# A third PSUM bank for attention scores, one bank for the turned P, and weight magnitudes in unused score columns

### What does this kernel compute?

```python
# x: 8 x 100 x 1024; ctx: 8 x 722 x 256, of which the causal mask leaves the first 100 rows; 16 heads of 64
def attn(q, kv_in):
    qp = q @ Wq.T
    k, v = split(kv_in @ Wkv.T)
    scores = qh @ kh.T / sqrt(64)
    scores = where(causal, scores, finfo.min)
    return (softmax(scores) @ vh) @ Wout.T

def ffn(x):                      # bitlinear: int8 rows of x, ternary weights
    h = bitlinear(x, w1)         # 1024 -> 4096
    return bitlinear(gelu(h), w2)

x = x + tanh(g_xattn) * attn(layernorm(x), ctx)
x = x + tanh(g_ffn) * ffn(layernorm(x))
```

### What was edited?

The scores get a third bank: groups use banks 3, 4 and 6 in turn, and a pair of groups waits for the exponentials up to the first group of the pair before. The turned P keeps bank 5 alone, so each transpose waits for the copy of the one before. `least` gets four slots. At each slot VectorE takes the minima of the new scores before, not after, the reciprocals of the last group's sums. The magnitude products of jobs 2 and up are no longer units of the rotating banks: they are issued in front of the scores, as two 64-column products added up in the last 64 columns of a score bank, two slots (Wq) or three slots (Wout) after the maxima were taken; a mask operation on the result follows. The scaling and the split of a job move with that: `scale` comes one slot later for Wq and two for Wout, the halves of Wout one slot later.

```diff
-        peaks_b = region_d[:, 0:P // 2].bitcast(BF16)
+        peaks_b = region_d[:, 0:3 * P // 2].bitcast(BF16).rearrange("p (r m) -> p r m", r=3)
...
+        peaks_at = {}
         for s, job in job_slot.items():
-            units = slot_units.get(s + 1, [])
-            lead = [u for u in units[:1] if u[1] == "K"]
-            slot_units[s + 1] = lead + [(job, "M", 0)] + units[len(lead):]
+            peaks_at.setdefault(s + (2 if job < KC else 3), []).append(job)
...
-        ORDER = [0, 1] + [job_slot[t] for t in sorted(job_slot)]
+        ORDER = [0, 1] + [job for s in sorted(peaks_at) for job in peaks_at[s]]
...
+        def peak_diag(job):
+            return peaks_b[:, 0 if job < KC else 1 + job % 2]
+        def score_bank(g):
+            return bank[(3, 4, 6)[g % 3]]
+        def peak_out(job, s):
+            return score_bank(s + job // KC)[:, 512 - P // 2:]
...
                 # ScalarE, exponentials
-                        last = nc.scalar.activation(sm[:, s % NSM, b, :], bank[3 + s % 2][0:S, b * S:(b + 1) * S],
-                                                    ACT.Exp, bias=least[:, s % 2, b:b + 1], scale=-1.0,
+                        last = nc.scalar.activation(sm[:, s % NSM, b, :], score_bank(s)[0:S, b * S:(b + 1) * S],
+                                                    ACT.Exp, bias=least[:, s % 4, b:b + 1], scale=-1.0,
...
-                    nc.scalar.copy(pT[:, g % 2, :], bank[5 + g % 2][0:S, 0:HALF]).then_inc(pT_out, 1)
+                    nc.scalar.copy(pT[:, g % 2, :], bank[5][0:S, 0:HALF]).then_inc(pT_out, 1)
...
-                if s - 2 in job_slot:
-                    split_hi(job_slot[s - 2])
+                for job in peaks_at.get(s, []):
+                    split_hi(job)
...
+            def peak(job, s):
+                dve.wait_ge(scores_done, s + 1 + job // KC)
+                link(nc.vector.tensor_reduce(wg[:, job:job + 1], peak_out(job, s), AX.X, ALU.max))
             def scale(job):
-                find_peak((job, "M", 0), job, 1)
                 g = wg[:, job:job + 1]
+                if job < 2:
+                    find_peak((job, "M", 0), job, 1)
+                else:
+                    link(nc.vector.tensor_scalar(g.bitcast(I32), g.bitcast(I32), EXPONENT, None, ALU.bitwise_and))
...
             for s in range(NGROUP):
+                for job in peaks_at.get(s, []):
+                    peak(job, s)
+                for g in (s, s + 1) if s % 2 == 0 else ():
+                    dve.wait_ge(scores_done, g + 1)
+                    nc.vector.tensor_reduce(least[:, g % 4, :],
+                                            score_bank(g)[0:S, 0:HALF].rearrange("p (b k) -> p b k", b=HB),
+                                            AX.X, ALU.min).then_inc(min_done, 1)
                 if s:
                     invert_sums(s - 1)
-                for g in (s, s + 1) if s % 2 == 0 else ():
-                    dve.wait_ge(scores_done, g + 1)
-                    nc.vector.tensor_reduce(least[:, g % 2, :],
...
-                if s - 1 in job_slot:
-                    scale(job_slot[s - 1])
+                for job in peaks_at.get(s, []):
+                    scale(job)
...
-                if s - 3 in job_slot:
-                    split_lo(job_slot[s - 3])
+                for job in peaks_at.get(s - 1, []):
+                    split_lo(job)
...
                 # TensorE, scores of pair q
-                    pe.wait_ge(exp_done, 2 * q)
+                    pe.wait_ge(exp_done, 2 * q - 1)
+                for job in peaks_at.get(2 * q, []):
+                    pe.wait_ge(diag_made, DIAG_AT[job])
+                    for i in range(2):
+                        nc.tensor.matmul(peak_out(job, 2 * q), ones_b, peak_diag(job)[:, i * P // 2:(i + 1) * P // 2],
+                                         start=(i == 0), stop=(i == 1))
...
             def turn_p(g):
                 pe.wait_ge(normed, g + 1)
-                if g >= 2:
-                    pe.wait_ge(pT_out, g - 1)
+                if g:
+                    pe.wait_ge(pT_out, g)
                 for b in range(HB):
-                    last = nc.tensor.transpose(bank[5 + g % 2][0:S, b * S:(b + 1) * S], sm[:, g % NSM, b, :],
+                    last = nc.tensor.transpose(bank[5][0:S, b * S:(b + 1) * S], sm[:, g % NSM, b, :],
...
                 # TensorE, the loop over slots
-                held = []
                 for unit in slot_units.get(s, []):
-                    ks = part_of_q.get((s, unit), range(KC))
-                    if unit[1] == "M" and unit is not slot_units[s][-1] \
-                            and slot_units[s][slot_units[s].index(unit) + 1][1] == "Q":
-                        held.append(unit)
...
+                    project(*unit, part_of_q.get((s, unit), range(KC)))
```

More of the change, by code:

```diff
@@ L142, in flamingo_layer @@
         same = region_m[:, 0:NG * REST].rearrange("p (g t) -> p g t", g=NG)
-        least = sb("least", [S, 2, HB], F32)
+        least = sb("least", [S, 4, HB], F32)
         ssum = sb("ssum", [S, 2, HB], F32)
@@ L174, in flamingo_layer @@
         wv_in, v_ws, peaks_made, peak_found, ws_done = sems("wv_in v_ws peaks_made peak_found ws_done")
-        w_hi, w_lo = sems("w_hi w_lo")
+        w_hi, w_lo, diag_made = sems("w_hi w_lo diag_made")
         proj_done, qk_out, v_out, scores_done, min_done = sems("proj_done qk_out v_out scores_done min_done")
@@ L234, in flamingo_layer @@
         for s in sorted(slot_units):
-            begun += sorted((u for u in slot_units[s] if u not in begun), key=lambda u: (u[1] != "M" or s < 0, NUMBER[u]))
+            begun += [u for u in slot_units[s] if u not in begun]
             begun += [u for (at, u), ks in part_of_q.items() if at == s and u not in begun]
@@ L247, in projected @@
             e.wait_ge(proj_done, NUMBER[unit] + 1)
-        ORDER = [0, 1] + [job_slot[t] for t in sorted(job_slot)]
+        ORDER = [0, 1] + [job for s in sorted(peaks_at) for job in peaks_at[s]]
         AT = {job: n for n, job in enumerate(ORDER)}
+        DIAG_AT = {job_slot[s]: n + 1 for n, s in enumerate(sorted(job_slot))}
         EVEN = S // 16 * 16
@@ L845, in largest @@
                 power_below(v)
-                nc.vector.tensor_scalar(peaks_b, ident_b[:], v, 1.0 / TOP, ALU.mult, ALU.mult).then_inc(peaks_made, 1)
+                nc.vector.tensor_scalar(peak_diag(job), ident_b[:], v, 1.0 / TOP, ALU.mult, ALU.mult)\
+                    .then_inc(peaks_made if job < 2 else diag_made, 1)
             def find_peak(unit, first, count):
@@ L1004, in _ @@
             for s in range(NGROUP):
+                for job in peaks_at.get(s, []):
[5 more added lines that the diff above has]
+                                            AX.X, ALU.min).then_inc(min_done, 1)
                 if s:
                     invert_sums(s - 1)
-                for g in (s, s + 1) if s % 2 == 0 else ():
-                    dve.wait_ge(scores_done, g + 1)
-                    nc.vector.tensor_reduce(least[:, g % 2, :],
-                                            bank[3 + g % 2][0:S, 0:HALF].rearrange("p (b k) -> p b k", b=HB),
-                                            AX.X, ALU.min).then_inc(min_done, 1)
                 for t in tiles_rounded(s - 1):
@@ L1248, in project @@
                     else:
-                        last = nc.tensor.matmul(out[:, 0:P], ones_b, peaks_b, start=True, stop=True)
+                        last = nc.tensor.matmul(out[:, 0:P], ones_b, peak_diag(c), start=True, stop=True)
                 elif kind == "K":
@@ L1276, in scores @@
                 else:
-                    pe.wait_ge(exp_done, 2 * q)
+                    pe.wait_ge(exp_done, 2 * q - 1)
[4 more added lines that the diff above has]
+                                         start=(i == 0), stop=(i == 1))
                 for h in range(2):
-                    nc.tensor.matmul(bank[3 + h][0:S, 0:HALF], ident_b[0:S, 0:S],
+                    nc.tensor.matmul(score_bank(2 * q + h)[0:S, 0:HALF], ident_b[0:S, 0:S],
                                      mask.rearrange("p b k -> p (b k)"), start=True, stop=False)
@@ L1284, in scores @@
                         rows = slice(HD * h, HD * (h + 1))
-                        last = nc.tensor.matmul(bank[3 + h][0:S, b * S:(b + 1) * S], q_T[rows, c % 2, t],
+                        last = nc.tensor.matmul(score_bank(2 * q + h)[0:S, b * S:(b + 1) * S], q_T[rows, c % 2, t],
                                                 k_T[rows, c % 2, t], start=False, stop=(b == HB - 1))
@@ L1357, in turn_free @@
                 if n == 0:
-                    pe.wait_ge(pT_out, NGROUP)
+                    pe.wait_ge(exp_done, NGROUP)
                 elif n == 1:
```

### Where does the old version spend its time?

How to read it: one execution, slowest core, us unless ns; L and a number is a source line. 1 busy time by engine, 2 the same in 40 slices (tenths; PEclk the granted TensorE clock), 3 DMA queues, 4 the chain that set the end, 5 groups by cost and what they waited for, 6 DMA issues and landing times.

```text
span 471.7 us, 8005 instructions
## 1 busy us (share of the span) xinstructions
PE 434.2 (92%) x2934; PEld 265.9 (56%) x2934; DVE 285.0 (60%) x576; ACT 260.2 (55%) x583; POOL 149.3 (32%) x145
## 2 busy tenths in 40 slices
PE   5849979998979797999999999999998999999996
PEld 3636545766656565766556664445443456655553
DVE  1895883868789898752214824788886683222222
ACT  3743867777668786975387854587666640000000
POOL 1220111111257676841000020677658760000000
PEclk9958979999999999999999999999998999999999
DMA  8980694887249877779388722678997983000111
GB/s 224 240 309 22 205 334 173 310 300 307 70 153 365 307 260 256 238 255 397 105 305 306 245 85 87 209 156 251 188 223 218 235 155 92 34 35 35 52 39 38
DMA packets 51807, 92.18 MB, mean 195 GB/s; under 512 B 29720, under 2 KB 31768, under 8 KB 51640
## 3 DMA queue, kind: packets, MB, share of 16 engines
q1 hardware_dynamic: 51768, 91.67, 61.8%
HBM read 81.82 MB, written 3.28 MB: 180 GB/s over the span
## 4 chain that ended last, share of the span: by engine, by line
PE 64%; DVE 12%; ACT 8%; DMA 4%; issue 4%; POOL 4%; SPq 2%; ACTq 0%; POOLq 0%; DVEq 0%
PE pair L1226 25%; PE pair L1430 18%; PE pair L1258 4%; PE pair L1393 4%; PE bank L1308 3%; POOL region_i L545 3%; PE pair L1252 3%; DVE region_w L941 2%; SPq L465 2%; PE pair L1285 2%; ACT region_q L701 2%; PE bank L1295 2%; DMA region_aw<-region_c 2%; ACT region_i L666 1%; DVE region_w L869 1%
## 5 line engine op out<-in xcount | busy, mean ns | idle before, releaser
L545 POOL TENSOR_SCALAR region_i<-stage,wtot 128x1024 int16<-128x1024 f32 x64 | 75.5, 1189 | 51.5 <-DVE region_w L941 29.2
L1393 PE MATMUL pair<-region_w,region_q 128*128 128x512 fp8e4 (+1 forms) x448 | 89.9, 384 | 1.2 <-ACT region_aw L770 1.1
L1226 PE MATMUL pair<-region_x,region_w 128*128 128x400 f16 x384 | 71.3, 336 | 8.8 <-DVE wg L852 8.8
L1226 PE MATMUL pair<-region_aw 128*128 128x400 f16 x384 | 66.8, 333 | 0.0
L1393 PEld LDWEIGHTS pair<-region_w,region_q 128*128 128x128 bf16 (+1 forms) x448 | 39.0, 99 | 48.8 <-issue 2.8
L581 POOL TENSOR_TENSOR region_q<-region_q,srcp 100x400 f32<-100x400 f32 x32 | 31.0, 969 | 111.9 <-DVE srcp L1001 111.9
L1226 PEld LDWEIGHTS pair<-region_x,region_w 128*128 128x128 f16 x384 | 35.9, 99 | 36.9 <-DVE wg L852 11.4
L1226 PEld LDWEIGHTS pair<-region_aw 128*128 128x128 f16 x384 | 37.2, 98 | 26.3
L666 ACT ACTIVATE region_i<-stage 128x1024 bf16<-128x1024 f32 x45 | 47.7, 1060 | 5.1 <-DMA stage<-w 3.3
L1194 DVE TENSOR_TENSOR region_q<-pair,region_q 128x384 f32<-128x384 f32 (+1 forms) x16 | 9.2, 574 | 60.3 <-PE pair L1430 58.2
L1430 PE MATMUL pair<-region_aw,region_w 128*128 128x416 bf16 x256 | 45.2, 339 | 0.0
(11 more groups left out here) (159 smaller groups left out, 649.4 us busy)
## 6 DMA issues: line engine op xcount, KB each, us to landing
stage<-w SPq DMA_DIRECT2D x120, 512.0 KB, 4.8
region_w<-wq SPq DMA_DIRECT2D x8, 512.0 KB, 4.8
region_w<-wout SPq DMA_DIRECT2D x8, 512.0 KB, 5.3
region_x<-x_t SPq DMA_DIRECT2D x4, 800.0 KB, 6.2
region_w<-x_tok SPq DMA_DIRECT2D x8, 384.0 KB, 12.8
region_w<-wkv SPq DMA_DIRECT2D x8, 256.0 KB, 4.6
out_t<-region_q SPq DMA_DIRECT2D x8, 208.0 KB, 1.9
out_t<-region_q SPq DMA_DIRECT2D x8, 192.0 KB, 1.9
```

What stands on the lines that cost most here:

```text
L545: nc.gpsimd.tensor_scalar(wint[:, int_slot(t), :], stage_tile(n), wtot[:, p // 2, 2:3], 0.0, ALU.mult, ALU.add).then_inc(w_int, 1)
L1226: last = nc.tensor.matmul(out, wk[a], xk[b], start=(k == first and n == 0), stop=(k == final and n == 2))
L1393: last = nc.tensor.matmul(out[g * REST:g * REST + w, :], x, w1_q[:, j:j + 4, kk, :], start=(kk == 0), stop=(kk == KC - 1))
```

### How fast was the old version?

| what | value |
|---|---|
| median of 3 runs | 476.22 us (475.98 to 477.18) |
| profiled execution | 473.54 us, span in the trace 471.7 us |
| TensorE (PE) busy | 434.2 us, 92% of the span |
| VectorE (DVE) busy | 285.0 us, 60% |
| ScalarE (ACT) busy | 260.2 us, 55% |
| GpSimd (POOL) busy | 149.3 us, 32% |
| mean granted TensorE clock | 0.975 of full speed |

### Did it help?

The kernel now needs 1.2% less time.

The changed kernel took 470.06 us (median of 6 runs, 468.32 to 470.94), the kernel before 476.13 us (6 runs, 474.01 to 477.18): a ratio of 0.9875, with a 95% interval of 0.984 to 0.9909, or about 6 us. All ratios go by fast runs alone; the slow runs, 470.36 us with the reciprocals first and 480.45 us with the products in the rotating banks, stand in the medians and ranges only.

What follows compares the result with a forecast made beforehand. TensorE, busy 158.35 of 175 us, bounds the attention loop; 8.8 + 6.7 + 2 = 17.5 us at most, less 4 and 2 to 3, leaves about 10, taken as 9: 467.3 us, range 460.5 to 474.5 us.

Steps and rivals of the forecast that it cites:

- The waits of the scores: In the attention loop, scores stand 6.7 us, in seven waits, behind the previous group's exponentials; a third bank removes most.
- the clock: Around the 3.24 us score wait at 64.19 us, granted clock was 0.62; if the clock holds, 1.5 to 2 us return.
- The magnitude products: Projections writing the rotating banks wait 8.8 us, in four waits, for VectorE's product read; moving the products out removes it.
- VectorE's give-back: From 146 to 170 us VectorE, with added mask operations and coinciding weight halves, may set the pace; 4 us given back.
- The single bank of the turned P: Each transpose of P waits for ScalarE's copy of the one before; another 2 to 3 us taken off.
- The strongest way to a slower time: Single bank and bunched VectorE work cost TensorE 1 us in each of some 20 slots; about 480 us; slower chance 0.10.

### Why was the prediction right, and where its sum was not?

The forecast was 467.3 us, about 9 us faster, and the kernel took 470.06 us, about 6 us faster (ratio 0.9875, 0.984 to 0.9909). The main cause of the gain is the third score bank: with it (and one bank for the turned P) as the only change to the kernel before, the time was 469.84 us (ratio 0.9867, 0.9791 to 0.9943), and with the bank swap alone taken back out of the changed kernel it was 482.0 us (ratio 1.0132, 1.0073 to 1.0191). The other two parts, the minima ahead of the reciprocals and the magnitude products in the score columns, about cancel. With the third bank in place, the minima first cost 8.4 us (469.84 to 478.23 us), and moving the products then brought back 8.2 us (478.23 to 470.06 us).

The way that was forecast is the way that it went; that the size came as near as it did is partly luck. The forecast's terms leave 10.5 to 11.5 us, of which it took 9 without saying why. Two prices were wrong, both towards too large a gain: 8.8 us for the products, which brought 2.2 us with the reciprocals first, and nothing for the minima first. The 6 to 7 us taken off for VectorE and the single bank covered most of that, for reasons that were only in part the right ones.

**The waits of the scores, and the clock.** The prediction counted 6.7 us of waits for exponentials, most of which should go, and 1.5 to 2 us from a granted clock of 0.62 around the longest of them. That step was right. With the third bank alone the stretch from the first to the eighth pair of scores fell from 75.54 to 68.65 us, 6.9 us: the 6.1 us of these waits in it went, TensorE's idle time fell from 7.74 to 3.83 us as other waits came in, and its busy time from 67.80 to 64.82 us, with the mean granted clock at 1.00 instead of 0.95. So the clock gave back about 3 us, more than the term for it.

**The magnitude products.** The prediction counted 8.8 us of waits of the Q projections for a read product. The waits did go, but the sum of this term was too large. With the third bank in place and the reciprocals first, moving the products into the score columns took the time from 469.84 to 467.65 us, within the spread of the runs. It shortened the first stretch by 2.9 us (68.65 to 65.74) and the second, from the eighth to the sixteenth pair of scores, by nothing (89.71 to 90.22 us), though 8.0 us of the waits had stood there. In that second stretch TensorE now waited 6.0 us for the copy of the turned P, 2.0 us for low halves of weights and 0.8 us for a diagonal matrix, which together are its 8.77 us of idle time.

**VectorE's give-back, for the most part from another cause.** The prediction took off 4 us, for VectorE being busy for 22.2 of 24 us in this stretch, for a mask operation per job and for two halves in one slot. The place was right. Of the listed causes, low halves show as the 2.0 us of waits just named, and a mask operation takes about 0.14 us. The larger part is one that the prediction gave no price: the minima ahead of the reciprocals. The reciprocal releases GpSimd, and when it stands directly in front of two clips, these run against a normalisation and two roundings and take 4.11 us; with the reciprocal in front of the minima they take 2.32 us, and with the clips in front of the reciprocal 1.28 us.

What that costs is beyond doubt with the products still in the rotating banks: 478.23 us with the minima first, 469.84 us with the reciprocals first, 469.11 us with the minima first and the clips ahead of the reciprocal. The last of these keeps the late normalisation, so that is not the cost. Nor is it VectorE's time as such: with the clips ahead it was busy for 75.85 us of the second stretch against 76.09 us, for its clips took 4.6 us less and its writes of diagonal matrices, which met GpSimd instead, 3.9 us more. The cost is that VectorE reads the product behind the stalled clips: TensorE waited 15.2 us for that read with the minima first and 7.0 us with the clips ahead, and its mean granted clock in the stretch was 0.90 against 0.98.

In the changed kernel the same order costs less, and the times alone do not settle it; both traces point the same way. There the diagonal matrices are written behind the stalled clips, and TensorE waited 4.5 us for them; with the reciprocals first 0.8 us and with the clips first 0.9 us. The second stretch fell from 93.53 us to 90.22 and 90.96 us, all of it idle time (12.40 us to 8.77 and 9.54 us). The two kernels took 467.65 and 466.65 us, and their intervals overlap that of the changed kernel.

The Trainium skill, page "SBUF — State Buffer", section "SBUF: two separate sides", says that VectorE and GpSimd share a port pair as an exclusive lock, which whichever starts first holds for a whole instruction while the other is blocked; on VectorE's side this holds for operations in a two-port mode, and for those with two SBUF inputs against a GpSimd operation that reads SBUF. The trace agrees in kind: in the changed kernel the first clip at 155.73 us took 0.66 us by itself, the normalisation that met it 1.20 us instead of 0.85 us, and the pair of clips ended only after all three of GpSimd's operations. No run here shows which mode the clips ran in. The page "VectorE: DVE Perf Modes" of the Trainium skill, section "The perf-mode tier table", lists reductions as running in the plain mode only; the normalisation took its shortest 0.85 us while minima ran, which agrees.

**The single bank of the turned P.** The prediction took off 2 to 3 us for it. With the third score bank as the only change the waits for the copy were 0.9 us; in the changed kernel they were 6.0 us. Even so, two score banks and two banks for the turned P were 12 us slower than the changed kernel (482.0 against 470.06 us), so the swap pays well. How much these waits alone cost is open, and with it whether the single bank is why the moved products gained nothing in the second stretch: all eight banks were in use, so three for the scores together with two for the turned P were not run. What two halves in one slot cost was not run by itself either.

**The strongest way to a slower time** was the single bank and the bunched VectorE work costing 1 us in each of some 20 slots. It did not come: the waits for the copy came six times. The second stretch did get longer, by 5.8 us in the traces. With the reciprocals first it was still 2.5 us longer than before, all of it TensorE's busy time (81.45 against 79.02 us), at a mean granted clock of 0.98 instead of 1.00.

### What carries over to other kernels?

A wait that disappears from one engine is worth what the next wait in line lets through. Here 8.0 us of waits for the read product went from a stretch, and 8.8 us of waits for other work stood in their place; so look up what each of these operations would wait for next before giving the term its price. An operation that releases another engine has a place in the order of its own: put it in front of work that does not disturb the released engine, or behind the work that would. Where two engines must collide, ask which operations stand behind the collision, and let them be ones that nobody waits for. And when a change has several parts, a stretch-by-stretch cut of the two traces shows which part gained and which gave back, where the total hides both.

### What did the runs show of the hardware?

- A clip on VectorE (128x1024, int16 to fp8) that takes 0.66 us alone did not get in between GpSimd's operations: two clips took 4.11 us, and ended after a normalisation and two roundings that ran back to back. The second clip, 3.53 us long, waited for the whole row of operations and not for one of them.
- GpSimd is slowed in turn: its normalisation took 0.85 us beside minima read from PSUM and 1.20 us when it met a clip.
- A lower granted clock can cost as much as the idle time beside it. With the minima first and the products in the rotating banks the second stretch had 13.4 us of idle time, and TensorE was busy for 85.96 us at a mean clock of 0.90; with the clips moved it was 8.0 us of idle time, and 80.59 us at 0.98 for the same work. But the sum of the idle time does not settle the clock: 8.7 us of it stood beside a clock of 1.00 in the kernel before, and 8.0 us beside 0.96 with the third bank alone.
